# First expert stage of a two-layer decoder: the bias of a tile as one product of 12 rows, one unused product a group, and weights of the next two stages loaded a stage earlier

## Chip, cores and metric

The kernel runs on one core of one Trainium2 chip. The metric is the device time of one execution in microseconds, lower is better. A core has five engines with their own instruction streams: PE (TensorE, matrix products), DVE (VectorE), ACT (ScalarE), POOL (GpSimd) and SP (SyncE, which here only issues DMAs). They synchronise by semaphores.

## What is computed

The program is a decoder of two layers over 32 sequences of 128 rows and 128 channels. The stage that the change is about is the feed-forward block of layer 0, a mixture of eight experts with two chosen for each row:

```python
logits = jnp.einsum('btd,de->bte', x, Wg) + bg
top2_vals, top2_idx = jax.lax.top_k(logits, 2)
scores = jax.nn.softmax(top2_vals, axis=-1)
...
h = jnp.einsum('btd,edh->bteh', x, W1) + b1[None, None]
h = jax.nn.gelu(h, approximate=False)
y = jnp.einsum('bteh,ehd->bted', h, W2) + b2[None, None]
out = jnp.einsum('bted,bte->btd', y, combine)
return _layer_norm(x + out, gamma, beta)
```

An expert has 128 input channels, 512 hidden channels and 128 output channels. After it come the self attention of layer 1, its cross attention and a second expert block.

## The kernel before

The program is a row of stages (`layer0_attention`, `layer0_experts`, `layer1_self_attention`, `layer1_cross_attention`, `layer1_experts`), called from `decoder`. Each runs inside `phase`, which ends with a barrier over all engines, so no instruction of a stage starts before the last one of the stage ahead of it. Inside a stage every engine has its own list of instructions in written order; it runs them one after the other and waits at semaphores.

**The expert stage**, `layer0_experts` (L715). The rows are sorted by expert. For each half of the sequences, 16 x 2 x 128 chosen rows and some padding make 40 tiles of 128 rows, each of one expert. POOL scatters the normed rows to DRAM (`xs`, L882), 32 indirect DMAs a half. Then the 80 tiles run as a stream. Four tiles make a group (`TG`), two groups a turn of the loop (`RING`, `TPT` = 8 tiles), ten turns in all; nine of them are a hardware loop (L1236), the last is written out.

In the stream PE does, in this order: for a new group `turn_tiles` (L1184 on): `DENSE` products of the identity with an old staging buffer, 512 columns each, whose result is overwritten (L1188), then four transposes (L1191). For each tile `up` (L1194 on) two tiles ahead (`LEAD`), then `down` (L1206 on). Products in 32 bits are avoided by splitting: the weights and the activations are each two halves in 16 bits (`wts`, `xh`, `xl`, `hh`, `hl`), so `up` takes three products for each of four chunks of 128 hidden channels (L1201). Which expert's weights these are is known only on the chip: `experts_of` (L1217) reads the table `whose` into PE's registers at the start of a turn, and every address of a weight or of a bias is worked out from such a register, by a register instruction in PE's own stream ahead of the product. The first bias is added by a fourth product a chunk (L1202), whose stationary operand is three rows (the bias as a sum of three 16-bit parts, `bias3`) and whose moving operand is three rows of ones. `down` has twelve products (L1213) and one for the second bias (L1214).

```python
for c in range(CH):
    out = bank[2 + t % 4][:, c * P:(c + 1) * P]
    for n, (w, x) in enumerate(((0, xh), (1, xh), (0, xl))):
        pe.matmul(out, weight(v, 0, w, c), x[:, r, cols], start=n == 0, stop=False)
    m = pe.matmul(out, rows3[:, bass.ds(v + c * P, P)], ones[0:3, :], start=False, stop=True)
m.then_inc(up_ps, 1)
```

ACT turns the transposed rows to 16 bits (L1104), applies Gelu (L1109) and rounds its result (L1112); DVE forms the remainders (L1042, L1047) and copies the results out (L1054). SP loads the rows of a group (L835) and stores its results (L839), ahead of that the weights of the experts (L822, L824) and the three bias rows (L828).

**The two stages after it.** `layer1_self_attention` and `layer1_cross_attention` begin with DMAs of their weights, written first on SP (L1332 and L1334, 13 of them; L1667 to L1674, 14 of them). All engines that use them wait for all of them (`w_in`). In both stages each engine also increments, at its start, the semaphores of the buffers that it will fill, one instruction each (`open_stages`, L76); on DVE, ACT and PE these stand ahead of the wait for the weights. After the wait DVE prepares constants and masks (L1377 on, L1713 on), and the pipeline over the sequences starts.

Of the kernel before, what the change touches and what calls it, by code (L numbers as in the profile page):

```python
# [714 lines left out]
def layer0_experts(nc, a, xres, xn, address, gate, xs, ys):  # L715
# [14 lines left out]
    WARM, DENSE = 4, 2  # L730
    STRIDE = 4 * HID4
    BIG = 3.0e38
    with phase(nc) as ctx:
        def sb(name, shape, dt=F32):
            return ctx.enter_context(nc.sbuf_tensor(f"e0_{name}", shape, dt))
# [27 lines left out]
        bias3 = sb("bias3", [3, E, STRIDE], BF16)  # L763
# [24 lines left out]
        combined, nearly = sem("combined"), sem("nearly")  # L788
# [23 lines left out]
        def _(sp):  # L812
# [40 lines left out]
            for r in range(RING):  # L853
                sp.wait_ge(y_out[r], 16 * (HALVES * TURNS + 1))

# [42 lines left out]
        def _(dve):  # L898
# [52 lines left out]
            dve.tensor_tensor(upto_me[:, :], before_me[:, :], ident[:, :], ALU.add).then_inc(consts, 1)  # L951

# [168 lines left out]
        def _(pe):  # L1121
# [57 lines left out]
            rows3 = bias3[:, :, :].rearrange("p e d -> p (e d)")  # L1179
# [14 lines left out]
            def up(i, t, v):  # L1194
                r, cols = t // TG, slice(t % TG * P, (t % TG + 1) * P)
                pe.wait_ge(xl_ready, i * RING + (r + 1 + RING))
                pe.wait_ge(hidden_ready, i * TPT + (t + 1))
                for c in range(CH):
                    out = bank[2 + t % 4][:, c * P:(c + 1) * P]
                    for n, (w, x) in enumerate(((0, xh), (1, xh), (0, xl))):  # L1200
                        pe.matmul(out, weight(v, 0, w, c), x[:, r, cols], start=n == 0, stop=False)  # L1201
                    m = pe.matmul(out, rows3[:, bass.ds(v + c * P, P)], ones[0:3, :], start=False, stop=True)  # L1202
                m.then_inc(up_ps, 1)

            def down(i, t, v):
# [8 lines left out]
                pe.matmul(out, ones[0:3, :], rows3[:, bass.ds(v + HID4, P)], start=False, stop=True).then_inc(down_ps, 1)  # L1214
# [12 lines left out]
            pe.wait_ge(bias_in, 48)  # L1227
# [13 lines left out]
def layer1_self_attention(nc, a, xres, acc, address, gate, ys):  # L1241
# [10 lines left out]
    with phase(nc) as ctx:  # L1252
# [3 lines left out]
        def sem(name):  # L1256
            return nc.alloc_semaphore(f"s1_{name}")

        wq, wk, wv = sb("wq", [P, HID]), sb("wk", [P, P]), sb("wv", [P, D])
        wo = sb("wo", [P, HC, P])  # L1260
        gin, bin_ = sb("gin", [P, 1]), sb("bin", [P, 1])
        rows = sb("rows", [P, 4, P])
        ident, identb = sb("ident", [P, P]), sb("identb", [P, P], BF16)
        mask_f = sb("mask_f", [P, P])
# [13 lines left out]
        w_in, consts_g, consts, vsteps, vgate, pgate, tgate = (  # L1278
            sem("w_in"), sem("consts_g"), sem("consts"), sem("vsteps"), sem("vgate"), sem("pgate"), sem("tgate"))
# [4 lines left out]
        NLOADS = 12  # L1284
# [40 lines left out]
        @block.sync  # L1325
        def _(sp):
            for dst, src in ((wq[:, :], a.s1_wq), (wk[:, :], a.s1_wk), (wv[:, :], a.s1_wv),
                             (wo[0:D, :, :], a.s1_wo[0:HID // 2, :].rearrange("(j p) d -> p j d", p=D)),
                             (wo[D:P, :, :], a.s1_wo[HID // 2:HID, :].rearrange("(j p) d -> p j d", p=D)),
                             (gin[:, :], a.s1_gin), (bin_[:, :], a.s1_bin), (ident[:, :], a.ident),  # L1330
                             (mask_f[:, :], a.causal)):
                sp.dma_start(dst, src).then_inc(w_in, 16)  # L1332
            for n, src in enumerate((a.L0_ffn_gamma, a.L0_ffn_beta, a.L1_attn_lno_g, a.L1_attn_lno_b)):
                sp.dma_start(rows[:, n, :], src.rearrange("(a d) -> a d", a=1).to_broadcast([P, P])).then_inc(w_in, 16)  # L1334

        @block.gpsimd
        def _(pool):
            pool.memset(neghalf[:, :], -0.5).then_inc(consts_g, 1)
            pool.wait_ge(consts_g, 1)
            pool.wait_ge(w_in, 16 * (NLOADS + 1))  # L1340
# [119 lines left out]
        def _(act):  # L1460
            open_stages(act, t.xt, t.qh, t.kv, t.e, t.pt, t.aota, t.aotb)
            act.wait_ge(w_in, 16 * (NLOADS + 1))
# [39 lines left out]
        def _(pe):  # L1502
            open_stages(pe, t.xt_ps, t.qa_ps, t.qb_ps, t.kv_ps, t.s_ps, t.pt_ps, t.aot_ps,
                        t.out_ps)
            pe.wait_ge(w_in, 16 * (NLOADS + 1))
# [75 lines left out]
def layer1_cross_attention(nc, a, xres):  # L1581
# [8 lines left out]
    with phase(nc) as ctx:  # L1590
# [3 lines left out]
        def sem(name):  # L1594
            return nc.alloc_semaphore(f"c1_{name}")

        wq, wk, wv, wo = sb("wq", [P, P]), sb("wk", [P, P]), sb("wv", [P, P]), sb("wo", [P, P])
        bq, bk = sb("bq", [P, 1]), sb("bk", [P, 1])
        pick = {part: sb(f"pick_{part}", [P, HG, NG, REP, DH], F16) for part in COPIES}
        brow, parts = sb("brow", [1, NBIAS]), sb("parts", [1, 3, NBIAS], BF16)  # L1600
# [3 lines left out]
        ident, neghalf = sb("ident", [P, P]), sb("neghalf", [P, 1])  # L1604
# [17 lines left out]
        w_in, consts_g, parts_ready, bias_in, vsteps, vgate, tgate = (  # L1622
            sem("w_in"), sem("consts_g"), sem("parts"), sem("bias_in"), sem("vsteps"), sem("vgate"), sem("tgate"))
# [41 lines left out]
        def _(sp):  # L1665
            for dst, src in ((wv, a.c1_wv), (wo, a.c1_wo), (brow, a.c1_bias[:, 8 * P:10 * P]), (ident, a.ident)):
                sp.dma_start(dst[:, :], src).then_inc(w_in, 16)  # L1667
            for dst, src in ((wq, a.c1_wq), (wk, a.c1_wk)):
                for j in range(HG):
                    sp.dma_start(dst[:, :].rearrange("p (g j d) -> p j g d", g=NG, j=HG)[:, j, :, :],  # L1670
                                 src.rearrange("p (j g c d) -> p j g c d", j=HG, g=NG, c=REP)[:, j, :, 0, :]
                                 ).then_inc(w_in, 16)
# [913 lines left out]
```

## Time and profile before

| | us |
|---|---|
| median of three runs | 2347.52 |
| lowest and highest | 2344.44, 2356.87 |
| the profiled execution | 2355.14 |
| its span | 2353.4 |
| expert stream, first group to last product | 275.7 |

Busy share of the span: PE 72%, DVE 67%, ACT 55%, POOL 36%. The profile names an instruction by its line, engine and operation, with output and inputs as the program's tiles without their buffer number (`e_bank<-e_xh,e_wts`). In the rows of groups, what stands after the bar is busy time, mean duration in ns, and the idle time just before those instructions with what ended it. In a timeline the columns are start, length, engine, line and operation, with neighbours of one kind merged (x4); idle time before it stands in brackets with what ended it.

### The profile page before, as it was taken

The numbers are of one execution on the slowest core, as the hardware profiler recorded it, in microseconds if no ns is written. First come the engines' busy times: TensorE is split into PE (matmuls) and PEld (weight loads), VectorE is DVE, ScalarE is ACT, GpSimd is POOL, SyncE is SP. The second block draws the span as 40 slices with busy tenths as digits, with TensorE's granted clock in tenths as the row PEclk, the third lists the DMA queues.
The fourth block names the chain that finished last, engine by engine and source line by source line (L and its number), as shares of the span: only waits on it lengthen the run. The fifth ranks groups of instructions, "written<-read, shape, count | busy, mean of one in ns | idle before, by whom it ended". The sixth has DMA issues, their size and how long they took to land. (4 is left out here: it accounts for less than half of the span.)

```text
span 2353.4 us, 50038 instructions
## 1 busy us (share of the span) xinstructions
PE 1686.0 (72%) x14899; PEld 1193.5 (51%) x14935; DVE 1575.7 (67%) x5503; ACT 1286.7 (55%) x3522; POOL 842.0 (36%) x964
## 2 busy tenths in 40 slices
PE   4888899658999858887888477777777753388720
PEld 3666666555666535555556244445444532266520
DVE  1677777543323358888888488988888876366742
ACT  0888888423344336666666377777777732344310
POOL 1000000155021136666454132323222227774646
PEclk8899999758999969999999667776666655699865
DMA  5011111022111100000000000000000003565522
GB/s 138 5 78 41 41 41 77 22 85 73 36 58 49 56 12 9 9 10 9 0 0 0 13 5 5 5 4 5 4 4 4 0 22 118 174 212 185 186 89 56
DMA packets 101275, 114.17 MB, mean 49 GB/s; under 512 B 25938, under 2 KB 70298, under 8 KB 99106
## 3 DMA queue, kind: packets, MB, share of 16 engines
q1 hardware_dynamic: 79650, 70.92, 9.9%
q0 software_dynamic: 12288, 25.19, 3.4%
q10 hardware_dynamic: 9216, 16.78, 1.9%
q8 instruction: 35, 0.57, 0.1%
q14 instruction: 86, 0.70, 0.1%
HBM read 59.32 MB, written 53.49 MB: 48 GB/s over the span
## 5 line engine op out<-in xcount | busy, mean ns | idle before, releaser
L1702 POOL TENSOR_TENSOR c_sc<-c_over,c_ex 128x512 f32<-128x512 bf16 x128 | 148.8, 1163 | 376.0 <-DVE c_over L1779 376.0
L1843 ACT ACTIVATE c_ex<-c_sc,c_nmx 128x128 f32<-128x128 f32 x512 | 163.6, 390 | 84.0 <-POOL c_sc L1702 79.2
L1484 ACT ACTIVATE s_ex<-s_bank,s_nmx 128x128 f32<-128x128 f32 x512 | 149.3, 395 | 102.6 <-DVE s_nmx L1441 102.6
L530 ACT ACTIVATE eh<-eh,nmx 128x128 f32<-128x128 f32 x512 | 163.9, 398 | 25.4 <-DVE nmx L457 25.3
L1930 PE MATMUL c_bank<-c_ident,c_sc 128*128 128x128 f32 x512 | 118.4, 375 | 70.7 <-POOL c_sc L1702 69.7
L383 POOL TENSOR_TENSOR rstd<-mom,neghalf 128x1 f32<-128x1 f32 x64 | 35.2, 550 | 361.0 <-DVE mom L434 361.0
L2111 POOL DMA_INDIRECT e_yg<-slots_out,e_address x128 | 123.1, 962 | 106.2 <-DMA slots_out<-e_yo 54.3
L1358 POOL TENSOR_TENSOR s_ex<-s_ex,s_rcp 128x512 f32<-128x512 f32 x128 | 135.7, 1060 | 63.5 <-DVE s_rcp L1452 62.8
L1047 DVE TENSOR_TENSOR e_hl<-e_hidden,e_hh 128x512 f16<-128x512 f32 x80 | 55.4, 692 | 148.8 <-ACT e_hh L1112 148.8
L2101 POOL DMA_INDIRECT slots_in<-e_xn,e_address x128 | 128.3, 1002 | 53.0 <-issue 38.7
L1756 DVE MAX8 c_top<-c_sc 128x8 f32<-128x128 f32 x512 | 111.8, 280 | 37.4 <-ACT c_sc L1833 32.3
L1764 DVE MATCH_REPLACE8 c_rest<-c_top,c_sc 128x128 f32<-128x128 f32 x512 | 135.5, 276 | 0.0
L1930 PEld LDWEIGHTS c_bank<-c_ident,c_sc 128*128 128x128 f32 x512 | 79.2, 189 | 98.1 <-issue 94.8
L1345 POOL TENSOR_TENSOR s_rstd<-s_mom,s_neghalf 128x1 f32<-128x1 f32 x128 | 70.6, 551 | 144.0 <-DVE s_mom L190 143.8
L1772 DVE MAX8 c_next<-c_rest 128x8 f32<-128x128 f32 x512 | 110.7, 279 | 4.9 <-DVE c_rest L1764 4.9
L1109 ACT ACTIVATE e_hidden<-e_bank 128x512 f32<-128x512 f32 x80 | 47.8, 598 | 105.3 <-PE e_bank L1202 105.3
L452 DVE TENSOR_TENSOR eh<-bank,btab 128x512 f32<-128x512 f32 x128 | 87.7, 685 | 23.8 <-PE bank L639 23.8
L1490 ACT COPY s_pt<-s_bank 128x512 f32<-128x512 f32 x128 | 80.0, 626 | 41.9 <-PE s_bank L1556 41.8
L2451 PE MATMUL e_bank<-e_xh,e_wts 128*128 128x128 f16 x512 | 73.6, 237 | 34.5 <-DVE e_xl L2268 13.5
L1516 PE MATMUL s_bank<-s_xt,s_wq 128*128 128x128 f32 x512 | 72.1, 299 | 32.8 <-ACT s_xt L1466 32.8
L1448 DVE TENSOR_REDUCE s_total<-s_ex 128x4 f32<-128x512 f32 x128 | 87.2, 681 | 10.8 <-ACT s_ex L1484 10.5
L893 POOL DMA_INDIRECT e_yg<-slots_out,address x32 | 31.1, 971 | 175.4 <-issue 123.3
(421 smaller groups left out, 5477.8 us busy)
## 6 DMA issues: line engine op xcount, KB each, us to landing
e_xg<-slots_in SPq DMA_DIRECT2D x84, 256.0 KB
slots_in<-zeros SPq DMA_DIRECT2D x16, 1024.0 KB
slots_out<-e_yo ACTq DMA_DIRECT2D x64, 256.0 KB, 2.9
slots_out<-e_yo SPq DMA_DIRECT2D x20, 256.0 KB, 2.1
e_staged<-in_L_ffn_W SPq DMA_DIRECT2D x16, 256.0 KB, 3.8
e_staged<-in_L_ffn_keys SPq DMA_DIRECT2D x16, 256.0 KB, 3.6
e_staged<-in_L_ffn_values SPq DMA_DIRECT2D x16, 256.0 KB, 3.7
xres<-in_x SPq DMA_DIRECT2D x4, 512.0 KB, 6.0
```

Source lines behind the costliest of these rows:

```text
L452: dve.tensor_tensor(eh[:, s, g * 512:(g + 1) * 512], bank[s][g % 2][:, :], btab[:, g * 512:(g + 1) * 512], ALU.add).then_inc(t.biased.sem[ ...
L530: m = act.activation(eh[:, s, h * P:(h + 1) * P], eh[:, s, h * P:(h + 1) * P], ACT.Exp, bias=nmx[:, s, h:h + 1])
L1358: pool.tensor_tensor(e, e, rcp[:, s, g * HG:(g + 1) * HG].unsqueeze(2).to_broadcast([P, HG, P]), ALU.mult).then_inc(t.p.sem[s], 1)
L1484: m = act.activation(ex[:, s, h * P:(h + 1) * P], bank[s][g % 2][:, h % HG * P:(h % HG + 1) * P], ACT.Exp, bias=nmx[:, s, h:h + 1])
L1702: pool.tensor_tensor(sc[:, s, g * 512:(g + 1) * 512].rearrange("p (h k) -> p h k", h=HG), over[:, s, :, :], ex[:, s, :].rearrange("p (h k) ...
L1756: m = dve.max(top[:, s, h, :], sc[:, s, h * P:(h + 1) * P])
L1764: m = dve.match_replace(rest[:, s, h % HG, :], top[:, s, h, :], sc[:, s, h * P:(h + 1) * P], -3.0e38)
L1772: m = dve.max(next_[:, s, h, :], rest[:, s, h % HG, :])
L1843: m = act.activation(ex[:, s, h % HG * P:(h % HG + 1) * P], sc[:, s, h * P:(h + 1) * P], ACT.Exp, bias=nmx[:, s, h:h + 1])
L1930: m = pe.transpose(bank[s][g % 2][:, j * P:(j + 1) * P], sc[:, s, h * P:(h + 1) * P], ident[:, :])
L2101: pool.indirect_dma_start(xs, bass.IndirectOffsetOnAxis(ap=address[:, q, k:k + 1], axis=0), xn[:, q, :], None).then_inc(scattered[b // HBA ...
L2111: pool.indirect_dma_start(yg[:, b % CR, q, k, :], None, ys[0:(b // (HSEQ // QUAD) + 1) * TILES * P, :], bass.IndirectOffsetOnAxis(ap=addre ...
```

## The change

1. The first bias of a tile is one product ahead of the others. `bias12` holds twelve rows an expert (three parts times four chunks, 128 wide). The moving operand `chunks` has, in the columns of chunk c, ones in the three rows that belong to c, so one product of 512 columns writes the bias of all four chunks (L1207 of the kernel after). The twelve other products add to it. The second bias lies in columns 128 to 255 of the first three rows.
2. `DENSE` is 1 instead of 2.
3. SP issues 15 DMAs for the bias instead of 3, each of eight pieces of 128 values, and behind them 13 DMAs for the weights of the self attention, all ahead of the first load of a group's rows. DVE makes `chunk` and `chunks` from the identity in two instructions behind L951.
4. The self attention's SP issues the cross attention's 14 DMAs; the waits for weights at the start of both attention stages are gone, since SP waits for these DMAs at the end of the stage that issues them, ahead of its barrier. The tiles for these weights now live from `decoder` on.

The diff, cut:

```diff
-    WARM, DENSE = 4, 2
+    WARM, DENSE = 4, 1
...
-        bias3 = sb("bias3", [3, E, STRIDE], BF16)
+        bias12, chunk, chunks = sb("bias12", [3 * CH, E, STRIDE], BF16), sb("chunk", [3 * CH, CH]), sb("chunks", [3 * CH, CH, P], BF16)
...
             for k in range(3):
-                sp.dma_start(bias3[k:k + 1, :, 0:HID4 + P], parts[k][:, :]).then_inc(bias_in, 16)
-
+                sp.dma_start(bias12[k:k + 1, :, P:2 * P], parts[k][:, HID4:HID4 + P]).then_inc(bias_in, 16)
+                for c in range(CH):
+                    row = k * CH + c
+                    sp.dma_start(bias12[row:row + 1, :, 0:P], parts[k][:, c * P:(c + 1) * P]).then_inc(bias_in, 16)
+
+            loads = load_self_weights(sp, a, next_w, next_in)
             for r in range(RING):
                 sp.sem_inc(y_out[r], 16)
...
+            sp.wait_ge(next_in, 16 * loads)
...
+            dve.tensor_reduce(chunk[:, :], ident[0:3 * CH, 0:3 * CH].rearrange("p (k c) -> p c k", c=CH), AX_X, ALU.add
+                              ).then_inc(consts, 1)
+            dve.wait_ge(consts, 4)
+            dve.tensor_copy(chunks[:, :, :], chunk[:, :].unsqueeze(2).to_broadcast([3 * CH, CH, P])).then_inc(consts, 1)
...
+                pe.matmul(bank[2 + t % 4][:, :], rows12[:, bass.ds(v, P)], chunks[:, :, :].rearrange("p c q -> p (c q)"),
+                          start=True, stop=False, skip_group_check=True)
                 for c in range(CH):
                     out = bank[2 + t % 4][:, c * P:(c + 1) * P]
                     for n, (w, x) in enumerate(((0, xh), (1, xh), (0, xl))):
-                        pe.matmul(out, weight(v, 0, w, c), x[:, r, cols], start=n == 0, stop=False)
-                    m = pe.matmul(out, rows3[:, bass.ds(v + c * P, P)], ones[0:3, :], start=False, stop=True)
+                        m = pe.matmul(out, weight(v, 0, w, c), x[:, r, cols], start=False, stop=n == 2, skip_group_check=True)
                 m.then_inc(up_ps, 1)
...
-                pe.matmul(out, ones[0:3, :], rows3[:, bass.ds(v + HID4, P)], start=False, stop=True).then_inc(down_ps, 1)
+                pe.matmul(out, ones[0:3, :], rows12[0:3, bass.ds(v + P, P)], start=False, stop=True).then_inc(down_ps, 1)
...
-            pe.wait_ge(bias_in, 48)
+            pe.wait_ge(bias_in, 16 * 3 * (1 + CH))
+            pe.wait_ge(consts, 5)
...
         @block.sync
         def _(sp):
-            for dst, src in ((wq[:, :], a.s1_wq), (wk[:, :], a.s1_wk), (wv[:, :], a.s1_wv),
...
-                sp.dma_start(dst, src).then_inc(w_in, 16)
...
+            sp.wait_ge(next_in, 16 * load_cross_weights(sp, a, next_w, next_in))
...
-            dve.wait_ge(w_in, 16 * (NLOADS + 1))
...
-            for dst, src in ((wv, a.c1_wv), (wo, a.c1_wo), (brow, a.c1_bias[:, 8 * P:10 * P]), (ident, a.ident)):
-                sp.dma_start(dst[:, :], src).then_inc(w_in, 16)
...
-            dve.wait_ge(w_in, 16 * 14)
...
+        cross_w = cross_weights(sb)
...
+            self_w = self_weights(mid)
+            layer0_experts(nc, a, xres, acc, address, gate, xs, ys, self_w)
+            layer1_self_attention(nc, a, xres, acc, address, gate, ys[0:80 * P, :], self_w, cross_w)
+        layer1_cross_attention(nc, a, xres, cross_w)
```

How the instructions stand on PE, at the first group and the first `up` of a turn of the loop. Before (ISA and REGISTER_ALU are the register instructions; e_bias is the bias tile, e_ones the ones):

```order
L1188 MATMUL e_bank<-e_staged,e_ident 128x512 x2
L1191 MATMUL e_bank<-e_ident,e_xg 128x128 x4
L1196 REGISTER_ALU
L1197 REGISTER_ALU
L1201 ISA
L1201 MATMUL e_bank<-e_xh,e_wts 128x128
L1201 ISA
L1201 MATMUL e_bank<-e_xh,e_wts 128x128
L1201 MATMUL e_bank<-e_xl,e_wts 128x128
L1202 REGISTER_ALU
L1202 MATMUL e_bank<-e_ones,e_bias 128x128
L1201 ISA
```

The same place after the change:

```order
L1197 MATMUL e_bank<-e_staged,e_ident 128x512
L1200 MATMUL e_bank<-e_ident,e_xg 128x128 x4
L1205 REGISTER_ALU
L1206 REGISTER_ALU
L1207 ISA
L1207 MATMUL e_bank<-e_chunks,e_bias 128x512
L1212 REGISTER_ALU
L1212 MATMUL e_bank<-e_xh,e_wts 128x128
L1212 ISA
L1212 MATMUL e_bank<-e_xh,e_wts 128x128
```

Four bias products of 128 columns and four register instructions for them have become one product of 512 columns and one register instruction, ahead of the twelve; the number of the others is as it was. A tile (the rest of `up`, one wait for each of `up` and `down`, `down` and its bias) holds 23 register instructions before and 20 after.

On SP, around the bias rows, before:

```order
L822 DMA e_staged<-in_L_ffn_W 128x512
L824 DMA e_staged<-in_L_ffn_W 128x4x128
L828 DMA e_bias<-e_part 1x8x640 x3
L835 DMA e_xg<-slots_in 128x512 x2
L847 UNCONDITIONAL_BRANCH
```

And after, from the middle of the bias rows on:

```order
L828 DMA e_bias<-e_part 1x8x128
L831 DMA e_bias<-e_part 1x8x128 x4
L828 DMA e_bias<-e_part 1x8x128
L831 DMA e_bias<-e_part 1x8x128 x4
L1267 DMA s_wq<-in_s_wq 128x1024
L1267 DMA s_wk<-in_s_wk 128x128
L1267 DMA s_wv<-in_s_wv 128x64
L1267 DMA s_wo<-in_s_wo 64x8x128 x2
L1267 DMA s_gin<-in_s_gin 128x1
L1267 DMA s_bin<-in_s_bin 128x1
L1267 DMA s_ident<-in_ident 128x128
L1267 DMA s_mask_f<-in_causal 128x128
```

The loads of the self attention's weights stand between the last bias row and the first load of tile rows.

## Rows read from the trace of the kernel before

**Rows 1.** Expert stream by stretch: us; busy PE, PEld, DVE, ACT, POOL; clock, DMA, GB/s

```profile
539.30:815.00 275.70, 265.00 (x2482) 171.07 (x2480) 87.09 (x143) 110.22 (x181) 58.48 (x61) 0.98 0.16 50
```

**Rows 2.** Groups of instructions on the page: Gelu in the expert stream

```profile
L1109 ACT ACTIVATE e_hidden<-e_bank 128x512 f32<-128x512 f32 x80 | 47.8, 598 | 105.3 <-PE e_bank L1202 105.3
```

**Rows 3.** Timeline of PE: one tile, then the head of the next group

```profile
560.32 0.29 PE L1201 MATMUL e_bank<-e_xh,e_wts 128*128 128x128 f16 x2
...
560.60 0.22 PE L1202 MATMUL e_bank<-e_ones,e_bias 3*128 3x128 bf16 x1
560.75 0.28 PE L1201 MATMUL e_bank<-e_xh,e_wts 128*128 128x128 f16 x2
...
562.04 0.28 PE L1213 MATMUL e_bank<-e_wts,e_hh 128*128 x2
...
562.22 0.28 PE L1213 MATMUL e_bank<-e_wts,e_hh 128*128 x2
...
562.82 0.22 PE L1214 MATMUL e_bank<-e_bias,e_ones 3*128 x1
562.97 1.99 PE L1188 MATMUL e_bank<-e_staged,e_ident 128*128 128x512 f32 x4
564.79 0.60 PE L1191 MATMUL e_bank<-e_ident,e_xg 128*128 128x128 f32 x4
```

**Rows 4.** Lines on PE's sequencer: count, ns, first and last start in us

```profile
L1214 PEldq ALU_OP  x4: 32/32/32, 593.6 to 602.1; - x4
...
L1236 PEldq ALU_OP  x1: 32/32/32, 602.2 to 602.2; - x1
...
L1185 PEldq FUSED_REGOPS  x1: 42/42/42, 603.9 to 603.9; - x1
```

**Rows 5.** Timeline of PE: the last `down` of the stream, after a wait

```profile
814.21 0.35 PE L1213 MATMUL e_bank<-e_wts,e_hh 128*128 x2
...
814.45 0.35 PE L1213 MATMUL e_bank<-e_wts,e_hh 128*128 x2
```

**Rows 6.** Waits of PE over the nine loop turns: total us, times, longest

```profile
PE e_bank L1188 <- issue: 8.6, 8, 1.3
```

**Rows 7.** Timeline of PE: heads of the first loop turn and of the last turn

```profile
548.19 1.22 PE L1188 MATMUL e_bank<-e_staged,e_ident 128*128 128x512 f32 x1 [0.20 <-issue]
...
794.19 1.95 PE L1188 MATMUL e_bank<-e_staged,e_ident 128*128 128x512 f32 x4 [0.20 <-issue]
```

**Rows 8.** Timeline of PE: heads of two other loop turns

```profile
630.90 3.52 PE L1188 MATMUL e_bank<-e_staged,e_ident 128*128 128x512 f32 x4 [1.05 <-issue]
...
739.71 3.67 PE L1188 MATMUL e_bank<-e_staged,e_ident 128*128 128x512 f32 x4 [1.05 <-issue]
```

**Rows 9.** Start of the self attention: timeline of SP and DVE, then line L76

```profile
825.71 0.43 SPq L1334 DMA_DIRECT2D s_rows<-in_L_attn_lno_b  x1
830.64 0.23 DVE L1377 CAST s_identb<-s_ident 128x128 bf16<-128x128 f32 x1 [12.68 <-DMA s_rows<-in_L_attn_lno_b]
...
L76 DVEq EVENT_SEMAPHORE  x32: 21/21/21, 819.4 to 822.3; - x32
```

**Rows 10.** Start of the cross attention: timeline of DVE and PE, then line L76

```profile
1324.88 0.27 DVE L1713 MEMSET c_pick_qh<- 128x256 uint32 x1 [12.65 <-DMA c_bk<-in_L_xattn_bk]
...
1332.39 0.45 PE L1879 MATMUL c_bank<-c_ident,c_cx 128*128 128x128 f32 x1 [22.64 <-DMA c_cx<-in_ctx]
...
L76 PEldq EVENT_SEMAPHORE  x52: 51/51/51, 1316.3 to 1324.1; - x52
...
L76 DVEq EVENT_SEMAPHORE  x36: 21/21/21, 1316.2 to 1319.8; - x36
```

**Rows 11.** SP ahead of the stream: line L828, then the first row loads

```profile
L828 SPq DMA_DIRECT2D e_bias<-e_part x3: 632/632/1288, 517.6 to 519.6; - x3
...
535.48 0.81 SPq L835 DMA_DIRECT2D e_xg<-slots_in  x2
```

**Rows 12.** Timeline of DVE ahead of the first routing

```profile
480.33 0.29 DVE L924 COPY e_logit<-e_bank 128x128 f32<-128x128 f32 x1 [12.26 <-PE e_bank L1141]
```

More of the change, by code:

```diff
@@ L1178, in _ @@
             packed = wts[:, :, :, :, :].rearrange("p e k l d -> p (e k l d)")
[L1179 removed]
+            rows12 = bias12[:, :, :].rearrange("p e d -> p (e d)")
             def weight(v, kind, part, c):
@@ L1238, in _, with self_weights, load_self_weights, cross_weights @@
             turn(HALVES * TURNS - 1, True)
-def layer1_self_attention(nc, a, xres, acc, address, gate, ys):
+def self_weights(sb):
+    return (sb("s1_wq", [P, HID]), sb("s1_wk", [P, P]), sb("s1_wv", [P, 64]), sb("s1_wo", [P, HC, P]),
+            sb("s1_gin", [P, 1]), sb("s1_bin", [P, 1]), sb("s1_rows", [P, 4, P]), sb("s1_ident", [P, P]),
+            sb("s1_mask_f", [P, P]))
+def load_self_weights(sp, a, w, done):
+    wq, wk, wv, wo, gin, bin_, rows, ident, mask_f = w
+    loads = [(wq[:, :], a.s1_wq), (wk[:, :], a.s1_wk), (wv[:, :], a.s1_wv),
+             (wo[0:64, :, :], a.s1_wo[0:HID // 2, :].rearrange("(j p) d -> p j d", p=64)),
+             (wo[64:P, :, :], a.s1_wo[HID // 2:HID, :].rearrange("(j p) d -> p j d", p=64)),
+             (gin[:, :], a.s1_gin), (bin_[:, :], a.s1_bin), (ident[:, :], a.ident), (mask_f[:, :], a.causal)]
+    loads += [(rows[:, n, :], src.rearrange("(a d) -> a d", a=1).to_broadcast([P, P]))
+              for n, src in enumerate((a.L0_ffn_gamma, a.L0_ffn_beta, a.L1_attn_lno_g, a.L1_attn_lno_b))]
+    for dst, src in loads:
+        sp.dma_start(dst, src).then_inc(done, 16)
+    return len(loads)
+def cross_weights(sb):
+    return (sb("c1_wq", [P, P]), sb("c1_wk", [P, P]), sb("c1_wv", [P, P]), sb("c1_wo", [P, P]),
+            sb("c1_bq", [P, 1]), sb("c1_bk", [P, 1]), sb("c1_brow", [1, 2 * P]), sb("c1_ident", [P, P]))
+def load_cross_weights(sp, a, w, done):
+    wq, wk, wv, wo, bq, bk, brow, ident = w
+    loads = [(wv[:, :], a.c1_wv), (wo[:, :], a.c1_wo), (brow[:, :], a.c1_bias[:, 8 * P:10 * P]), (ident[:, :], a.ident)]
+    loads += [(dst[:, :].rearrange("p (g j d) -> p j g d", g=NG, j=HG)[:, j, :, :],
+               src.rearrange("p (j g c d) -> p j g c d", j=HG, g=NG, c=REP)[:, j, :, 0, :])
+              for dst, src in ((wq, a.c1_wq), (wk, a.c1_wk)) for j in range(HG)]
+    loads += [(dst[:, :], src.rearrange("(p a) -> p a", a=1)) for dst, src in ((bq, a.L1_xattn_bq), (bk, a.L1_xattn_bk))]
+    for dst, src in loads:
+        sp.dma_start(dst, src).then_inc(done, 16)
+    return len(loads)
+def layer1_self_attention(nc, a, xres, acc, address, gate, ys, w, next_w):
     SL = 4
@@ L1257, in sem @@
             return nc.alloc_semaphore(f"s1_{name}")
[L1259 to L1264, printed above, removed]
+        wq, wk, wv, wo, gin, bin_, rows, ident, mask_f = w
+        identb = sb("identb", [P, P], BF16)
         mask = sb("mask", [P, HG, P], BF16)
@@ L1578, in _, with layer1_cross_attention @@
                 "project_out": project_out})
-def layer1_cross_attention(nc, a, xres):
+def layer1_cross_attention(nc, a, xres, w):
     SL = 4
@@ L1621, in layer1_cross_attention @@
         picks = sem("picks")
-        w_in, consts_g, parts_ready, bias_in, vsteps, vgate, tgate = (
-            sem("w_in"), sem("consts_g"), sem("parts"), sem("bias_in"), sem("vsteps"), sem("vgate"), sem("tgate"))
+        consts_g, parts_ready, bias_in, vsteps, vgate, tgate = (
+            sem("consts_g"), sem("parts"), sem("bias_in"), sem("vsteps"), sem("vgate"), sem("tgate"))
         ctx_in = Stage(nc, "c1", "ctx_in", SL)
@@ L1665, in _ @@
         def _(sp):
-            for dst, src in ((wv, a.c1_wv), (wo, a.c1_wo), (brow, a.c1_bias[:, 8 * P:10 * P]), (ident, a.ident)):
-                sp.dma_start(dst[:, :], src).then_inc(w_in, 16)
[L1668 to L1672, printed above, removed]
-            for dst, src in ((bq, a.L1_xattn_bq), (bk, a.L1_xattn_bk)):
-                sp.dma_start(dst[:, :], src.rearrange("(p a) -> p a", a=1)).then_inc(w_in, 16)
             sp.wait_ge(parts_ready, 6)
```

41 lines of the change are left out of this document (15 added, 26 removed).

## Prediction

> **What bounds the kernel now.** I read the stream's window first, then the page's groups, then PE's timeline of one tile, PE's sequencer, PE's waits, and last the starts of the stages that the early loads touch. In the stream's 275.7 us PE is busy for 265.0 at a granted clock of 0.98 of 2.4 GHz, ACT for 110.2, DVE for 87.1 [rows 1]. Gelu waits 105.3 us in its 80 calls, always for PE's last bias product of an `up` [rows 2]. So a faster PE pays until it needs ACT's time: 110.2 / 80 = 1.38 us a tile.
>
> PE has two halves that can be late: the array, and the sequencer that works out addresses ahead of it. On the array one tile takes 562.97 - 560.32 = 2.65 us [rows 3]. Its `up` is four chunks of 0.43 (560.32 to 560.75): three 128-column products about 0.06 apart, which makes 0.18 with the next start, and some 0.25 around the three-row product, which starts 0.14 to 0.15 ahead of its successor. `down` does three products in 0.18 (562.04 to 562.22), and its bias product ends 0.15 before the next work.
>
> The sequencer passes the register step of the second bias four times between 593.6 and 602.1 [rows 4]. That is three tiles of 23 steps and one extra wait at a group's head, 70 in 8.5 us: **0.121 us a step** with the products between, or 2.8 us a tile. Where PE had just waited, two steps with their three products take 0.24 us [rows 5], while the same three take 0.18 when they are queued [rows 3]: 0.12 a step again. So today the sequencer is slower than the array within a group (2.8 against 2.65), and wins its lead back under the unused passes (562.97 to 564.79, 1.82 us) and the transposes (0.60) [rows 3]. At the loop's end it spends 602.2 to 603.9 = 1.7 us [rows 4], and there the array runs dry: PE waits eight times in nine turns for nothing but issue, 8.6 us in all [rows 6]. Eight tiles and two heads on the array are 8 x 2.65 + 2 x 2.42 = 26.0, with 1.1 of idle time 27.1; measured are (794.19 - 548.19) / 9 = 27.3 us a turn [rows 7].
>
> **The change, part by part.**
>
> *Bias product and unused product.* The sequencer loses three steps a tile: 20 x 0.121 = 2.42 us. Were it paced by products instead, of which 26 of 29 stay, it would be 2.8 x 26 / 29 = 2.5. The array loses four bias products (4 x 0.25) and gains one of 512 columns. Rows of the old kernel don't show that one. Its lower bound is four times the 0.06 of a queued product, less what overlaps, some 0.17; its upper bound is one pass of an unused product, 1.82 / 4 = 0.45 [rows 3]. I take 0.24, nearest to the queued 16-bit products, and 0.1 for an edge to the full products behind it: 2.65 - 1.0 + 0.34 = 2.0 (1.9 to 2.2). One unused product is two of the four passes: 0.91 less a head. A turn on the array becomes 8 x 2.0 + 2 x 1.51 = 19.0. The sequencer needs 8 x 20 steps and 8 for heads and `experts_of`, 168 x 0.121 = 20.4, and 1.7 at the loop's end: **22.1 us**. The sequencer is the later one, within a group (2.42 against 2.0, 1.7 lost in four tiles) by more than a head gives back (1.51), so it sets the pace throughout. Nine turns: 9 x (27.3 - 22.1) = **-46.8**. The last turn, 815.00 - 794.19 = 20.8 [rows 1, 7], by 20 / 23: **-2.7**. The stretch ahead of the loop loses 0.91 and some six steps (0.7): **-1.6**. ACT at 1.38 a tile and DVE at 87.1 / 80 = 1.09 stay below 2.42.
>
> *The clock.* At two loop heads the passes and what follows fell to 1.2 GHz after 1.05 us of idle time, 3.52 and 3.67 us instead of 1.99 [rows 3, 8]: 1.5 us a time. The change lengthens the idle time at loop ends and puts small gaps into tiles. From 0 more heads at the low clock to all nine the cost is 0 to 9 x 1.5 = 13.5; as two of nine are so already, I take two more: **+3**.
>
> *Early loads of the self attention.* DVE's first operation starts at 830.64, after 12.68 us of waiting for the last weight, whose DMA SP issued at 825.71 [rows 9]. Without that wait, DVE still has 32 semaphore increments ahead of it, which end at 822.3 [rows 9]. So not all 11 us from the stage's start are won, but 830.6 - 822.4 = **-8.2**. What is late next is DVE's own chain of constants, which starts at once.
>
> *Early loads of the cross attention.* There DVE starts at 1324.88, and its 36 increments end at 1319.8: **-5.0** [rows 10]. PE's 52 increments end at 1324.1; its first product now starts at 1332.39 and would start at 1327.4, so they stay hidden [rows 10]. In the self attention SP has nothing else to issue, and the wait for these loads at its end comes hundreds of us after them: nothing.
>
> *What SP must issue ahead of the stream.* Fifteen bias DMAs where three stood, and 13 loads. From 517.6 [rows 11] fifteen at 0.63 take till 527.1, thirteen at 0.43 to 0.5 [rows 9] till some 533.5; with one long issue of 1.29 [rows 11], 534.2. The first load of rows now issues at 535.48 [rows 11], set by the scatter that fills them. It is just covered. If every bias issue took 1.29, the loads would come some 9 us late, of which the queue of later loads recovers nothing; at the short end nothing is lost. I take **+1**. DVE's two added operations fall into its 12.26 us wait for PE's first routing product [rows 12]: nothing.
>
> **Sum**: -46.8 - 2.7 - 1.6 + 3 - 8.2 - 5.0 + 1 = -60.3. The profiled execution took 2355.1, 7.6 more than the median of three, 2347.5. It becomes 2294.8, the median **2287**.
>
> **The rivals.**
>
> *The array, not the sequencer, sets the pace*, because a step costs less when there are fewer products between. Then a turn is 19.0 + 1.1 of loop end = 20.1, and nine of them gain 65 instead of 47: 2269. For it: today the array sets a turn on the whole. Against: two separate rows give 0.12 a step.
>
> *The merged bias saves the array nothing.* If 512 columns cost what four times 128 did (0.25 each), the tile stays 2.65 and only the passes (20 x 0.91 = 18.2) and the loads (13.2 - 1) are won: 2347.5 - 30.4 = 2317. Against it: a three-row product takes 0.25 of a chunk where a full one takes 0.06 [rows 3], so what it costs is the change of shape, not the columns. The Trainium skill, page "TensorE: Matmul & The Clock Gate", section "Back-to-back issue gap", speaks for this rival: for an isolated product it gives a spacing that grows with the columns (N / 2.4 + 2.5 ns), by which four of 128 take 223 ns and one of 512 takes 216, and the sum would be this 2317. Its sustained figures (about 81 and 131 ns) would save 0.19 us a tile, an estimate, and give about 2302. The trace agrees with neither for the three-row products.
>
> *The clock stays low for a third of the stream.* A turn at 1.2 GHz stretches by 3.52 / 1.99 = 1.77 [rows 3, 8], 19.0 to 33.6; a third of ten turns costs (33.6 - 22.1) x 10 / 3 = 38: 2325.
>
> *Slower.* The unused passes and the bias products are work that keeps the array busy. With both halved, and gaps between register steps, the clock may be 1.2 GHz for the whole stream: a turn of 33.6, 9 x 6.3 + 3 = +60, less the 12.2 of the loads, **2395**. It decides once the turn is over about 28.6 on average, that is from 56% of the stream at the low clock. For it: two heads fell after only 1.05 us idle [rows 8]. Against: 0.98 over the stream [rows 1], and an array that would still be busy for 19 of 22 us.
>
> *The loads only move*: SP is 9 us late and the stream starts later by that, 2295, within the forecast's range.
>
> **How the numbers follow.** Forecast 0.73, array as the pace 0.11, a third at the low clock 0.07, no gain from the merge 0.05, slower 0.04. The range goes from the array's case with a tile of 1.9 (2262) to the forecast with the slower sequencer (+9), late loads (+6) and more low heads (+6): 2308. That holds most of the first two cases, 0.8. A difference of 0.5% (12 us) is about what a measurement of this kernel can tell from none. Faster than 2336: 0.93; within: 0.03; slower: 0.04.
>
> **What would show it.** Right: the steps for the second bias come every 2.4 us within a group; PE's idle time lies within tiles, ended by issue; the turn is about 22.1; the idle time at loop ends is 1.7 to 1.9; DVE starts 8 and 5 us earlier in the attention stages; the first load of rows still issues near 535.5. Wrong: a turn over 24 with the array busy throughout (the merge saved nothing), one under 20.5 (a step costs less than 0.12), or stretches at half clock beyond the loop heads.

## The result, and the profile after

| | us |
|---|---|
| before, median of four runs | 2348.53 (2344.44 to 2356.87) |
| after, median of four runs | **2307.74** (2305.83 to 2314.7) |
| ratio, 95% interval | 0.9829 [0.9802, 0.9855] |
| the profiled execution and its span | 2305.83, 2303.9 |

The change makes the kernel 1.7% faster, 41 us. The forecast was 2287, 2.6%: the direction was right, the time lies at the upper edge of the range, and a third of the gain is missing. When the same kernel ran again (e10 below), the ratio was 0.9834.

First the window of the expert stream, as in [rows 1] (us; busy PE, PEld, DVE, ACT, POOL; clock, DMA share, GB/s), and ACT's group for Gelu from the lines of that stretch (busy time and mean ns; idle time before it and what ended it).

```profile
541.10:778.40 237.30, 221.43 (x2200) 153.06 (x2200) 87.10 (x144) 110.18 (x181) 56.80 (x58) 0.94 0.18 58
```

```profile
L1118 ACT ACTIVATE e_hidden<-e_bank 128x512 f32<-128x512 f32 x80 | 47.8, 597 | 68.7 <-PE e_bank L1212 67.9 <-DVE e_hl L1056 0.8
```

The stream takes 237 us instead of 276, and Gelu's wait for PE falls from 105 us [rows 2] to 68. But the granted clock is 0.94 where it was 0.98. PE's timeline shows the tile: one that runs from the queue, and one that doesn't.

```profile
585.42 0.38 PE L1207 MATMUL e_bank<-e_chunks,e_bias 12*128 12x512 bf16 x1
585.74 0.28 PE L1212 MATMUL e_bank<-e_xh,e_wts 128*128 128x128 f16 x2
...
587.25 0.38 PE L1207 MATMUL e_bank<-e_chunks,e_bias 12*128 12x512 bf16 x1
...
589.38 0.38 PE L1207 MATMUL e_bank<-e_chunks,e_bias 12*128 12x512 bf16 x1
...
591.85 0.38 PE L1207 MATMUL e_bank<-e_chunks,e_bias 12*128 12x512 bf16 x1
```

Behind the head of a group (its unused product and its four transposes) a tile takes 587.25 - 585.42 = 1.83 us (2.65 before, [rows 3]); the merged bias product delays its successor by 0.32. Later in the same group a tile takes 591.85 - 589.38 = 2.47: the queue is empty, and the array waits for the sequencer. The sequencer's lines say the same (line, kind, count, ns, first and last start), over three tiles of one group, eight steps behind a head, and the loop's branch and load of numbers:

```profile
L1224 PEldq ALU_OP  x4: 32/32/32, 586.5 to 594.0; - x4
...
L1223 PEldq FUSED_REGOPS  x8: 46/46/46, 585.4 to 586.4; - x8
...
L1247 PEldq COMPARE_BRANCH  x9: 76/207/220, 570.8 to 759.8; - x9
...
L1227 PEldq TENSOR_LOAD <-e_whose x11: 605/1075/1161, 541.1 to 760.0; - x11
```

Three tiles and one extra wait are 61 steps in 7.5 us, **0.123 us a step**; in the kernel before it was 0.121 [rows 4]. PE's waits over the nine loop turns and at the head behind them, in the columns of [rows 6], and the heads of some turns in its timeline:

```profile
PE e_bank L1197 <- issue: 14.2, 10, 1.6
```

```profile
548.03 1.22 PE L1197 MATMUL e_bank<-e_staged,e_ident 128*128 128x512 f32 x1 [1.25 <-issue]
...
595.88 1.12 PE L1197 MATMUL e_bank<-e_staged,e_ident 128*128 128x512 f32 x2 [1.50 <-issue]
596.84 0.60 PE L1200 MATMUL e_bank<-e_ident,e_xg 128*128 128x128 f32 x4
...
618.19 2.07 PE L1197 MATMUL e_bank<-e_staged,e_ident 128*128 128x512 f32 x2 [1.50 <-issue]
620.05 1.06 PE L1200 MATMUL e_bank<-e_ident,e_xg 128*128 128x128 f32 x4
...
642.11 1.22 PE L1197 MATMUL e_bank<-e_staged,e_ident 128*128 128x512 f32 x1 [1.55 <-issue]
...
760.75 0.67 PE L1197 MATMUL e_bank<-e_staged,e_ident 128*128 128x512 f32 x1 [0.72 <-issue]
```

A turn whose head runs at 2.4 GHz takes 618.19 - 595.88 = **22.31** us. The next one begins after the same 1.5 us of idle time, but its unused product takes 2.07 instead of 1.12 and its transposes 1.06 instead of 0.60: 1.2 GHz, and the turn takes 642.11 - 618.19 = 23.92, **1.6 more**. By the distances of the heads eight of the nine turns are of the second kind, wholly or in part; below such a turn is said to fall, and one at full clock is called clean. The granted clock agrees: 0.89 to 0.93 in those eight, 1.00 in the clean one. The mean of the nine is (760.75 - 548.03) / 9 = 23.64. Of the turns before, five took 26.8, the last 26.0, and three fell. The third of these is the first loop turn, whose unused products took nearly twice the 1.99 of [rows 3]:

```profile
548.19 3.78 PE L1188 MATMUL e_bank<-e_staged,e_ident 128*128 128x512 f32 x4 [0.20 <-issue]
```

Last, the start of the stream (DVE's first routing, SP's first load of rows, PE's first head) and of the two attention stages, first their timeline, then DVE's lines for the semaphores:

```profile
478.63 0.29 DVE L929 COPY e_logit<-e_bank 128x128 f32<-128x128 f32 x1 [11.75 <-PE e_bank L1150]
...
533.02 0.43 SPq L1267 DMA_DIRECT2D s_rows<-in_L_attn_lno_b  x1
...
538.26 0.81 SPq L839 DMA_DIRECT2D e_xg<-slots_in  x2
...
541.10 1.12 PE L1197 MATMUL e_bank<-e_staged,e_ident 128*128 128x512 f32 x2 [3.11 <-DMA e_xg<-slots_in]
...
785.67 0.23 DVE L1410 CAST s_identb<-s_ident 128x128 bf16<-128x128 f32 x1 [4.37 <-issue]
...
1273.33 0.27 DVE L1733 MEMSET c_pick_qh<- 128x256 uint32 x1 [7.81 <-issue]
```

```profile
L76 DVEq EVENT_SEMAPHORE  x32: 21/21/21, 782.7 to 785.6; - x32
...
L76 DVEq EVENT_SEMAPHORE  x36: 21/21/21, 1269.5 to 1273.1; - x36
```

DVE starts right behind its own increments, as forecast: 3.0 us after the first of them in the self attention (11.2 before, [rows 9]) and 3.8 in the cross attention (8.7 before, [rows 10]). The first load of rows is issued 538.26 - 478.63 = 59.6 us after the first routing; before it was 55.2 [rows 11, 12]. SP is free at 533.5 and waits 4.8 us for the scatters.

Where the time went between the two profiled executions (a stage is counted from its first instruction to that of the next):

| part | forecast | traces |
|---|---|---|
| nine turns, with the clock | -43.8 | -33.3 |
| last turn, to the end of the stage | -2.7 | -3.3 |
| first head to the loop | -1.6 | -1.5 |
| start of the stream | +1 | +3.1 |
| self attention | -8.2 | -10.0 |
| cross attention | -5.0 | -2.8 |
| the other stages | 0 | -1.7 |
| sum | -60.3 | -49.5 |

The rest of the gap lies between one execution and a median: the profile before was 6.6 us above the median of its four runs, the profile after 1.9 below. Stages that no edit touches differ by some us between traces (the same cross attention took 588.3 in e1 and 593.9 here), so small edits are compared below by the length of the expert stage.

### The profile page after: what moved, and what is told of

Read it like the earlier page. It is cut to its first block and busy times, and to the rows that moved or that the text cites. A ratio compares the mean times of both kernels' runs of the same rounds, so it can differ in the third digit from the quotient of the medians.

```text
span 2303.9 us, 49284 instructions
## 1 busy us (share of the span) xinstructions
PE 1650.8 (72%) x14654; PEld 1180.9 (51%) x14655; DVE 1575.6 (68%) x5505; ACT 1285.2 (56%) x3522; POOL 843.3 (37%) x964
## 5 line engine op out<-in xcount | busy, mean ns | idle before, releaser
L452 DVE TENSOR_TENSOR eh<-bank,btab 128x512 f32<-128x512 f32 x128 | 87.6, 684 | 22.3 <-PE bank L639 22.3
L1799 DVE TENSOR_TENSOR c_over<-c_sc,c_next 128x512 bf16<-128x512 f32 x128 | 88.5, 692 | 5.6
L1587 PE MATMUL s_bank<-s_ident,s_ex 128*128 128x128 f32 x512 | 75.6, 281 | 21.8 <-ACT s_ex L1516 21.6
```

## The experiments

The theory from the traces: PE's sequencer sets the pace of the stream after the change; the clock, which falls at the ends of most turns, takes back most of what is missing in the stage. The main rival: the array, or another engine, sets the pace.

**e1. The early loads alone.** The kernel before, with part 4 and the loads of part 3; bias and unused products as they were.

```diff
+            loads = load_self_weights(sp, a, next_w, next_in)
             for r in range(RING):
                 sp.sem_inc(y_out[r], 16)
```

> The kernel before with only the early loads of both attention stages; bias products and two unused products as before. If the starts of the stages give what the traces show (DVE 8.3 and 4.8 us earlier) and the stream starts 3 us later because the loads collide with the last scatters: -10, so 2337 to 2339. If the early loads cost the stream nothing: -13, 2335. If the time merely moves: 2347.

2336.2, ratio 0.9940 [0.9923, 0.9958]: 14 us less by the ratio. The timeline of the stream's start:

```profile
481.51 0.29 DVE L926 COPY e_logit<-e_bank 128x128 f32<-128x128 f32 x1 [12.26 <-PE e_bank L1143]
...
527.22 0.45 SPq L1258 DMA_DIRECT2D s_rows<-in_L_attn_lno_b  x1
...
541.08 1.88 PE L1190 MATMUL e_bank<-e_staged,e_ident 128*128 128x512 f32 x4
```

The head comes 59.6 us after the first routing; after the change it is 62.5. With 3 bias DMAs ahead of them, the last load is issued 527.22 - 481.51 = 45.7 us after the first routing instead of 54.4, and the stream's start is as before (59.4); it is late only with the fifteen.

**e2. Two unused products.** The change with `DENSE` back at 2.

```diff
-    WARM, DENSE = 4, 1
+    WARM, DENSE = 4, 2
```

> The change, but with two unused products at the head of a group instead of one. Theory: PE's sequencer sets the pace (22.3 us a turn where the clock holds) and the array then has 20.8 us of work in a turn, so the second product lies in time that the array idles anyway; the idle time at a turn's end shrinks from 1.4 us, the clock stays at 2.4 GHz, and the 1.6 us that a turn with a low head loses come back on some eight turns: 2295. Rival, the array sets the pace: 20 products of 0.9 us more, 2326. Rival, the products are hidden but the clock falls all the same: 2308.

2314.6, ratio 0.9842 [0.9813, 0.9871]. The total can't tell it from the change; the stage is longer, 345.0 instead of 333.3, by two effects that work against each other. Two heads from PE's timeline, a turn apart, and the steps of the first `down` behind a head on its sequencer:

```profile
601.90 1.98 PE L1197 MATMUL e_bank<-e_staged,e_ident 128*128 128x512 f32 x4 [1.51 <-issue]
...
625.93 0.69 PE L1197 MATMUL e_bank<-e_staged,e_ident 128*128 128x512 f32 x1 [1.50 <-issue]
```

```profile
L1223 PEldq FUSED_REGOPS  x8: 46/46/46, 603.5 to 605.2; - x8
```

The clock mostly holds, in seven of nine turns by their heads, after the same 1.5 us of idle time. But a turn takes 625.93 - 601.90 = 24.03, 1.72 above the clean turn of the change: the second product is not hidden, against the theory. The same eight steps take 1.7 us here and 1.0 after the change: the sequencer stands still in the middle of them. **Its lead over the array is bounded**, and what the array does beyond it is paid nearly in full (1.72 of 2 x 0.91). Such an account would give the old turn too (192 steps of 0.121 and 1.8 at its end are 25.0, and a standstill at two heads fills it up to 26.8), but no run shows that it is the better one for the old kernel: there a tile starts every 2.65 us within a group, without a gap, and the array's own work gives the turn as well (see e11).

**e3. The unused product ahead of the loop's end.**

```diff
-                for _ in range(DENSE):
+                for _ in range(DENSE if r == 0 else 0):
                     pe.matmul(turned[r][:, :], ident[:, :], staged[:, 0, :],
...
                             lambda n, t: down(n, t, v[t]))
+                if not last:
+                    pe.matmul(turned[1][:, :], ident[:, :], staged[:, 0, :], start=True, stop=True)
```

> The change, with the unused product of a turn's first group moved to the end of the turn ahead, in front of the branch and the load of the experts' numbers, so that the array has 0.9 us of work while the sequencer spends 1.8 us there. Theory (the clock falls because of one unbroken idle time of 1.4 us): the idle time falls into two pieces, the clock stays, -1.6 us on some eight turns: 2295. Rival (what counts is the idle time in all, which stays): 2308.

2294.3, ratio **0.9761** [0.9735, 0.9788], 0.7% below the change, and the stage is 11.3 us shorter (322.0 against 333.3). PE's timeline over a turn's end, and the heads of the second groups of two turns, eight turns apart:

```profile
558.94 0.70 PE L1197 MATMUL e_bank<-e_staged,e_ident 128*128 128x512 f32 x1
...
614.39 1.13 PE L1236 MATMUL e_bank<-e_staged,e_ident 128*128 128x512 f32 x2
615.97 0.65 PE L1200 MATMUL e_bank<-e_ident,e_xg 128*128 128x128 f32 x4 [0.45 <-issue]
...
737.85 0.70 PE L1197 MATMUL e_bank<-e_staged,e_ident 128*128 128x512 f32 x1
```

The products are the same but for one (the last turn's first group goes without), only the place of nine differs. The idle time in one piece falls from 1.5 us to 0.45, the transposes behind it run at 2.4 GHz, and eight turns take (737.85 - 558.94) / 8 = 22.36 us each. So the missing time is the clock's, and the sequencer's pace of 22.3 is confirmed.

**e4. Three turns a loop pass.**

```diff
-            with pe.Fori(0, HALVES * TURNS - 1) as i:
-                turn(i, False)
+            with pe.Fori(0, (HALVES * TURNS - 1) // 3) as j:
+                turns(j, 3, False)
```

(`turns` loads the numbers of 26 tiles at once and writes out three turns.)

> The change, with PE's loop of nine turns written as three passes of three turns; the numbers of the experts are loaded once for three turns. Theory (the sequencer sets the pace and the clock falls at loop ends): six of nine loop ends of 1.77 us go (-10.6) and with them six low heads of 1.6 (-9.6): 2288. Rival (the loop end is hidden behind the array's work): 2308.

2304.3, ratio 0.9799 [0.9771, 0.9827], and the stage is as long as after the change (332.9): a miss by most of the 20 us. The sequencer's lines for the loop and for the load, and from PE's timeline two heads inside a pass, a turn apart, and the heads behind the two loop ends:

```profile
L1251 PEldq COMPARE_BRANCH  x3: 83/3329/3861, 621.4 to 764.2; - x3
```

```profile
L1227 PEldq TENSOR_LOAD <-e_whose x5: 605/2102/2134, 546.8 to 764.3; - x5
```

```profile
578.95 1.12 PE L1197 MATMUL e_bank<-e_staged,e_ident 128*128 128x512 f32 x2
...
600.19 1.12 PE L1197 MATMUL e_bank<-e_staged,e_ident 128*128 128x512 f32 x2
...
627.29 2.07 PE L1197 MATMUL e_bank<-e_staged,e_ident 128*128 128x512 f32 x2 [5.72 <-issue]
...
698.94 2.07 PE L1197 MATMUL e_bank<-e_staged,e_ident 128*128 128x512 f32 x2 [6.24 <-issue]
```

The two branches back over the long body take 3.3 and 3.9 us where that of the change takes 0.2, and the load of 26 numbers 2.1 where 10 take 1.1. PE idles 5.7 and 6.2 us there, and both heads behind run at 1.2 GHz. Inside a pass a turn takes 600.19 - 578.95 = 21.24, so a short end that goes is worth 1.07, not 1.77. The nine turns are 3.7 us shorter in all (209.0 against 212.7), and the stretch between the first head and the loop, with a longer load too, is 2.4 longer.

**e5. The loads behind the first rows.**

```diff
-            loads = load_self_weights(sp, a, next_w, next_in)
             for r in range(RING):
                 sp.sem_inc(y_out[r], 16)
...
+                if h == 0:
+                    loads = load_self_weights(sp, a, next_w, next_in)
                 with sp.Fori(h * TURNS, (h + 1) * TURNS - 1) as i:
```

> The change, with the 13 loads for the self attention issued behind the first two loads of rows instead of ahead of them. Theory: the stream starts 3 us later after the change (first head 91.7 us after the stage's start, 88.7 before) because these 1.5 MB fill the DMA engines while the last scatters of rows land; then the head comes at 88.7 to 89 again and the time falls by 3, to about 0.9817 of the kernel before. Rival: the fifteen bias DMAs hold SP up, and the head stays at 91.7. The self attention's start keeps its gain in both.

2302.7, ratio 0.9784 [0.9756, 0.9813]; its interval overlaps that of the change. The stage is 2.1 us shorter. Timeline of its start:

```profile
477.21 0.29 DVE L930 COPY e_logit<-e_bank 128x128 f32<-128x128 f32 x1 [11.75 <-PE e_bank L1151]
...
533.00 0.81 SPq L838 DMA_DIRECT2D e_xg<-slots_in  x2
...
537.29 1.02 PE L1198 MATMUL e_bank<-e_staged,e_ident 128*128 128x512 f32 x2
```

The rows' load is issued 55.8 us after the first routing and the head comes after 60.1, 2.4 sooner than after the change, with all fifteen bias DMAs still ahead. POOL issues the last of the scatters that SP waits for 53.5 us after the first routing here, 53.1 after the change and 52.9 before. So they are late in landing, not in issue: it is the loads' bytes that delay the last scatters, not SP's time.

**e6. e3 and e5 together.**

> The change with both edits: the unused product of a turn's first group ahead of the loop's end, and the loads behind the first rows. If the two add, 17 and 3 us off the change: 2291 on a chip where the change takes 2311, or 0.975 of the kernel before. If the start of the stream decides which turns fall to the low clock, anything up to the change's own time.

2293.5, ratio 0.9774 [0.9748, 0.9800]; by the stage (318.5) the two add: 14.8 us, against 11.3 and 2.1 alone (1.4 more than the sum, within what one execution differs from another). The total can't tell 3 us from none.

**e7. One unused product a turn.** e3, without the product at the head of the second group.

```diff
-                for _ in range(DENSE if r == 0 else 0):
+                for _ in range(0):
```

> The run with the unused product ahead of the loop's end, and none at the head of the turn's second group. Theory: the sequencer sets the pace and is held up only 0.25 us at that head, so the array's 0.9 us less buys 0.25 a turn: 2 us less, if the clock holds. Rival: the clock falls at that head too, 1.6 a turn, 14 us more.

2292.1, ratio 0.9751 [0.9731, 0.9770]. The products at the ends of two turns, eight turns apart, in PE's timeline:

```profile
566.06 0.70 PE L1236 MATMUL e_bank<-e_staged,e_ident 128*128 128x512 f32 x1
...
743.59 0.70 PE L1236 MATMUL e_bank<-e_staged,e_ident 128*128 128x512 f32 x1
```

That is 22.19 us a turn, 0.17 less than in e3: a product of 0.9 us a turn goes, and it was almost free. The clock holds.

**e8. No register steps for addresses.** The change with every tile of the loop on expert 0.

```diff
-                v = experts_of(i * TPT, TPT if last else TPT + LEAD)
+                v = [0] * (TPT + LEAD)
```

> The change with every tile of the loop on expert 0, so that PE has no register step for an address and no load of numbers in the loop (the outputs use the wrong weights for most tiles). Theory: with the sequencer out of the way the array sets the pace, 8 tiles of 1.8 us and two heads of 1.5, with little idle time at the loop's end: 17.5 to 19 us a turn instead of 23.6, the stream 42 to 55 us shorter. Rival (ACT, DVE or the row transfers set 22.3 us): no change beyond the clock's 12.

2252.0, ratio 0.9579 [0.9550, 0.9607]. Two heads of PE's timeline, eight turns apart:

```profile
558.32 0.70 PE L1197 MATMUL e_bank<-e_staged,e_ident 128*128 128x512 f32 x1
...
700.29 0.70 PE L1197 MATMUL e_bank<-e_staged,e_ident 128*128 128x512 f32 x1
```

26 of the 171 steps that the sequencer runs in a turn remain, those for waits and the loop. A turn takes 17.75 us, with PE busy throughout: the array alone, 8 x 1.83 and two heads of 1.6. No other engine holds the stream at 22.3. This settles the main question: **between 17.75 and 22.31 the sequencer sets the pace.**

**e9. Fewer steps.** e7 and e5 together, and `up` waits for the rounded rows at the first tile of a group only.

```diff
-                pe.wait_ge(xl_ready, i * RING + (r + 1 + RING))
+                if t % TG == 0:
+                    pe.wait_ge(xl_ready, i * RING + (r + 1 + RING))
```

> The run with one unused product a turn, with the loads behind the first rows, and with `up`'s wait for the rounded rows only at the first tile of a group (the other three tiles read the same rows), which takes six of 168 register steps out of a turn. Theory (the sequencer paces, 0.121 us a step): the stage, 320.3 us in that run, loses 2.5 by the loads and 10 x 0.73 = 7 by the steps: 311, about 0.971 of the kernel before. Rival (a wait's step is hidden behind queued products): 318.

2284.1, ratio **0.9740** [0.9723, 0.9757], below the change by nearly 1%: the best of the kernels that use the right weights. The products at the ends of two turns, eight turns apart, and the semaphore steps of `up`'s waits over one turn, in e7 and here:

```profile
567.01 0.70 PE L1238 MATMUL e_bank<-e_staged,e_ident 128*128 128x512 f32 x1
...
741.48 0.70 PE L1238 MATMUL e_bank<-e_staged,e_ident 128*128 128x512 f32 x1
```

```profile
L1206 PEldq EVENT_SEMAPHORE  x4: 51/51/51, 595.1 to 602.8; - x4
...
L1208 PEldq EVENT_SEMAPHORE  x1: 51/51/51, 595.7 to 595.7; - x1
```

A turn is 21.81, 0.38 below e7. The expectation counted six steps; by the traces four went: three of these, and one of the three register steps that work out the values of the dropped wait. That is 0.096 us a step, not far below the mean of 0.121. The stage takes 312.7 instead of 311.

**e10. The change once more.**

> The change itself once more, in more runs on the chip of its variants: 0.983 of the kernel before, and by the trace 8 of 9 turns with a low first group. If the falls depend on chance and not on the kernel, another number of them.

2302.1, ratio 0.9834 [0.9815, 0.9854]. By the granted clock of its turns (0.93 in seven, 1.00 in the first, 0.99 in the sixth) seven of nine fall, some for a part of their head only, where eight fell before. So chance has a part in it. The stage takes 329.9 instead of 333.3.

**e11. One unused product in the old kernel.** Nothing else of the change.

```diff
-    WARM, DENSE = 4, 2
+    WARM, DENSE = 4, 1
```

> The kernel before with one unused product a group and nothing else. Before, a turn of 27.3 us is 192 steps of 0.121, 1.77 at the loop's end, and two heads at which the sequencer stands still for 1.1 to 1.2 us with its queue full. With one product the standstill should nearly go: 25.5 us a turn where the clock holds, 16 us less in all (0.993). If leaving the product out alone makes the clock fall at every loop end, 1.6 x 7 comes back: 0.998. If both parts of the merge are needed for a gain (the array is the bound in the old kernel and its idle time only grows), 1.000.

2335.9, ratio 0.9958 [0.9938, 0.9978], between the two cases. Heads of PE's timeline:

```profile
574.25 0.69 PE L1188 MATMUL e_bank<-e_staged,e_ident 128*128 128x512 f32 x1 [1.44 <-issue]
...
599.33 1.22 PE L1188 MATMUL e_bank<-e_staged,e_ident 128*128 128x512 f32 x1 [1.01 <-issue]
...
625.98 0.79 PE L1188 MATMUL e_bank<-e_staged,e_ident 128*128 128x512 f32 x1 [1.06 <-issue]
```

A clean turn takes 25.08 us and one that falls 26.65; four of nine fall. The expert stage is 352.9, 15.4 below that of the kernel before, so leaving out one unused product pays without the merged bias too. The clean turn fits two accounts: on the array a tile still starts every 2.65 us, and PE is busy for 24.1 us of it and idle only at the loop's end, for 1.0; on the sequencer, 192 steps and the loop's end make 25.0.

By the stage the parts of the change are: the merge with its fifteen DMAs -23.9 (e1 to e2, 368.9 to 345.0), the unused product -11.7 (e2 to the change, 345.0 to 333.3). It would be 23 with the clock of e3 (322.0).

## Why the prediction was right and wrong

**Right: the mechanism and its pace.** The sequencer sets the pace after the change, with 0.123 us a step and 22.31 us in a clean turn, where 0.121 and 22.1 were forecast; e8 and e3 show it. The merged product costs 0.32 us to its successor where 0.34 with its edge was taken, and the array's tile became 1.83, just under the bounds of 1.9 to 2.2. The stretch ahead of the loop and the last turn came out within 0.6 us. The starts of the attention stages moved as their rows said, and e1 gives 14 us for the loads where 12 were forecast.

**Wrong: the term for the clock.** It was put at +3, "I take two more" heads, between 0 and 13.5. Eight of nine turns fell, and the nine turns are 212.7 - 9 x 22.31 = 11.9 us longer than clean ones. That is 8.9 of the 12.1 us that the stage's forecast missed; to rounding the clean turn adds 1.9, the stream's start 2.1, and the last turn takes 0.6 off. The bounds were sound, and the price of one fall was too (1.5 forecast, 1.6 measured). Two steps made the term small. The number of falls was chosen near the old kernel's two (its trace has three), where the text itself said that the idle time at every loop end would grow. And the sum takes 22.1, a turn without a fall, from 27.3, a mean that holds the old falls (26.8 without them), so +3 pays for two falls in all and not for two more.

**Wrong in size: the stream's start.** +1 was forecast, +3.1 came. The prediction looked at the time SP needs for its issues, and that just fitted, as it said: SP was free at 533.5. It didn't price what the issued bytes do to the scatters that are still landing (e5).

**Not decided: the old kernel's turn.** It was put together as 26.0 on the array and 1.1 of idle time, 27.1; a clean turn takes 26.8. Steps, the loop's end and a standstill of the sequencer (e2) give it too, and e11 fits both accounts. What the prediction did not have is the standstill: with two unused products it costs a turn of the new kernel 1.72 us (e2). The forecast wasn't hurt, since with one product it almost goes (e7 finds 0.17 us a turn in another one).

**Wrong in size too: the step to the median.** The measured median lies 20.7 us above the forecast. Of these, 10.8 are in the sum (-60.3 against -49.5); most of the rest is this step. 7.6 us were taken off the sum as the distance of the profiled execution to the median. The profile after lies 1.9 below its own median, so one execution against another carries some 9 us of scatter that no term of the sum holds.

**The rivals.** Neither the array as the pace nor a merge that saves nothing came: the merge alone is worth 23.9 us of the stage. On this the Trainium skill, page "TensorE: Matmul & The Clock Gate", section "Back-to-back issue gap", would have misled: neither its isolated formula (no gain) nor its sustained figures (an estimate of 0.19 us a tile) give the 0.82 by which the tile shrank, 2.65 to 1.83. The low clock came for the heads of most turns, not for a third of the stream. The same page's section "HAM oscillation — how this bites in real kernels" tells of products in bursts with DMA waits of some 3 to 5 us between them, where each burst starts at the low clock. The idle times here are shorter, so it does not settle this case: after 1.5 us eight of nine turns of the change fell, and two of nine in e2.

What stays open is which idle times make the clock fall. The length of the gap alone doesn't decide it (1.5 us both in e2 and after the change; in e11 a head held after 1.44 us and the next fell after 1.01), and the same kernel fell in eight turns once and in seven another time. e3 shows that less idle time in one piece avoids it here; why e2 escapes wasn't tried.

## What to carry to other kernels

Where addresses depend on data, count the register steps of PE's own stream and multiply by the pitch that the trace shows: that chain, not the array, can be the bound, and removing steps or waits that repeat pays even where PE reads over 90% busy. Filler products aren't free beyond the lead that the sequencer can build, and where one stands matters as much as how many there are (11.3 us of the stage for moving nine, 11.7 for leaving out twenty): put it in front of the place where the sequencer is busy with something else (a branch, a load of numbers). When an edit makes PE wait longer at a place that recurs, give the case that the clock falls at every recurrence a price and a chance of its own, whatever share fell before: here it was eight, two and four of nine turns in three kernels.

## What the runs showed of the hardware

- A backward branch on PE took 0.2 us over one turn, and 3.3 and 3.9 us over three (e4); loading 10 numbers into its registers 1.1 us, 26 numbers 2.1.
- A product of 512 columns on twelve rows delayed the next by 0.32 us, where a product of 128 columns on three rows took some 0.25 of a chunk of 0.43 before.
- After about 1.5 us of idle time at most loop ends, the clock fell in eight of nine turns in one kernel (seven in a second execution) and in two of nine in another.
- 1.5 MB of loads in front of a scatter's last rows delayed the first read of those rows by some 4 us, though the queue that issued them had been free for 4.8 us.
